# Rows of ones by a transfer, one store for three key parts, earlier loads of queries and keys in a four-layer Perceiver kernel

## What was changed

The rows of ones are copied by one transfer on SyncE from a small tile of ones, where GpSimd wrote them. The key parts in DRAM are laid out as head, dimension, part, row in place of head, part, dimension, row, and the three parts of a key tile leave in one transfer. SyncE loads the queries (in layer 3 both stacks) while keys are split, after the second key tile, where ScalarE issued these loads at the start of the attention block. In layers 2 and 3 the buffers of the key stacks exist already during the split, and SyncE loads the stacks of heads 0 and 1 behind key tiles 10 and 11 (items 11 and 12 of 18); their ones are copied first of all. In layer 2 the sixteen late value tiles are then all spread over the first sweep.

```diff
@@ -84,6 +84,7 @@
         self.ctxT = sb("ctxT", [P, DT, S])
         self.ident16 = sb("ident16", [P, P], BF16)
         self.adder = sb("adder", [P, 32])
+        self.unit_rows = sb("unit_rows", [ROWS_T, BANK], BF16)
         self.ahead = None
         self.early = None
         self.areas = [sb("area0", [P, AREA]), sb("area1", [P, AREA])]
@@ -1399,11 +1400,56 @@
     row = 0
     for parts in (3, 2, 1):
-        eng.dma_start(dst[row:row + parts * HD, :], kd[h, 0:parts, :, :]).then_inc(*landed.step(16))
+        eng.dma_start(dst[row:row + parts * HD, :], kd[h, :, 0:parts, :].rearrange("d p s -> p d s")).then_inc(*landed.step(16))
         row += parts * HD
 STACK_DMAS = 3
+class Keys:
+    def __init__(self, core, ks, kd, ring):
+        self.core, self.ks, self.kd, self.ring, self.fetched = core, ks, kd, ring, 0
+        self.ones_landed = core.counter("ones_landed")
+        self.landed = [core.counter(f"stack_in{i}") for i in range(ring)]
+        self.since = [c.count for c in self.landed]
+    def fetch(self, sp):
+        h = self.fetched
+        stack_keys(sp, self.of(h), self.kd, h, self.landed[h % self.ring])
+        self.fetched += 1
+    def of(self, h):
+        return self.ks[:, h % self.ring, :]
+    def arrived(self, h):
+        return self.landed[h % self.ring].reached(16 * STACK_DMAS * (h // self.ring + 1), since=self.since[h % self.ring])
+    def ones(self, sp):
+        rows = self.ks.shape[0] - STACK
+        sp.dma_start(self.ks[STACK:STACK + rows, :, :].rearrange("p r (c b) -> p (r c) b", b=BANK),
+                     self.core.unit_rows[0:rows, :].unsqueeze(1).to_broadcast([rows, self.ring * S // BANK, BANK])
+                     ).then_inc(*self.ones_landed.step(16))
+    def ones_in(self):
+        assert self.ones_landed.count > 0
+        return self.ones_landed.sem, self.ones_landed.count
+class Queries:
+    def __init__(self, core, qd, copies):
+        self.qd, self.copies, self.landed = qd, copies, core.counter("queries_in")
+    def fetch(self, sp):
+        for qs in self.copies:
+            stack_queries(sp, qs, self.qd, self.landed)
+    def all_in(self):
+        return self.landed.sem, self.landed.count
 def start_context(core, sp, src):
@@ -1416,7 +1462,13 @@
     core.context_in = landed.sem, landed.count
-def split_columns(core, jobs, values):
+def stores_by(i, ring):
+    return 16 * (i // ring + 1 + (PARTS - 1) * (i % ring < DT))
+def split_columns(core, jobs, values, queries, keys):
@@ -1449,7 +1501,7 @@
                     act.wait_ge(*made.reached(i + 1))
                     if i >= RING:
                         act.wait_ge(*rest.reached(i - RING + 1))
-                        act.wait_ge(*stored[r].reached(16 * PARTS * (i // RING)))
+                        act.wait_ge(*stored[r].reached(stores_by(i - RING, RING)))
                     src = core.bank[i % 4][:, 0:width]
                     nc.scalar.activation(full[:, r, 0:width], src, ACT.Identity, bias=bias)
                     nc.scalar.activation(part[:, 0, r, 0:width], src, ACT.Identity, bias=bias).then_inc(*whole.step())
@@ -1473,12 +1525,25 @@
             @block.sync
             def _(sp):
+                keys.ones(sp)
+                landed = lambda i: stored[i % RING].reached(stores_by(i, RING))
+                half = DT + (len(items) - DT) // DT
                 for i, (_, store, j, width, _) in enumerate(items):
                     sp.wait_ge(*rest.reached(i + 1))
-                    for k in range(PARTS):
-                        sp.dma_start(store(k, j), part[:, k, i % RING, 0:width]).then_inc(*stored[i % RING].step(16))
+                    for dst, src in store(j, part[:, :, i % RING, 0:width]):
+                        sp.dma_start(dst, src).then_inc(*stored[i % RING].step(16))
+                    if i == DT + 1:
+                        for q in range(DT):
+                            sp.wait_ge(*landed(q))
+                        queries.fetch(sp)
+                    if i == half + 1:
+                        for k in range(half - RING, half):
+                            sp.wait_ge(*landed(k))
+                    if i > half and keys.fetched < EARLY:
+                        keys.fetch(sp)
                 for c in stored:
                     sp.wait_ge(c.sem, c.count)
+                sp.wait_ge(*queries.all_in())
 def project_columns(core, w, srcT, width):
@@ -1502,6 +1567,9 @@
 FEW = 6
 WAITING = 10
 LATE = 16
+RING = 5
+LARGEST_RING = 4
+EARLY = 2
 class Values:
...
@@ -1554,16 +1622,14 @@
     QUAD = 4
     GROUPS = ST // QUAD
     STEPS = NH * GROUPS
-    RING = 5
     AFTER = 4
     LEAD = PER_HEAD + AFTER + 2
-    stack_in = [core.counter(f"stack_in{i}") for i in range(RING)]
-    shifted, weighed, mixed, scored, topped, best, parted, turned, placed, out_, ones_in = (core.counter(x) for x in (
-        "shifted", "weighed", "mixed", "scored", "topped", "best", "parted", "turned", "placed", "put", "ones_in"))
-    queries_in = core.counter("queries_in")
-    waiting, rest = values.early + WAITING, LATE - WAITING
+    shifted, weighed, mixed, scored, topped, best, parted, turned, placed, out_ = (core.counter(x) for x in (
+        "shifted", "weighed", "mixed", "scored", "topped", "best", "parted", "turned", "placed", "put"))
+    here = keys.fetched > 0
+    waiting = values.early + (0 if here else WAITING)
+    rest = ST - waiting
     with core.scratch() as sb:
-        ks = sb("ks", [STACK + ROWS_M, RING, S], BF16)
         pT = sb("pT", [P, 2, QUAD * T])
         strips = sb("strips", [P, NH, T])
         pm, m = sb("pm", [P, 2, TT, CUT]), sb("m", [P, 2, TT])
@@ -1571,23 +1637,23 @@
         with core.block() as block:
             @block.sync
             def _(sp):
-                for h in range(NH):
-                    if h == 1:
-                        sp.wait_ge(*queries_in.reached(16 * SLOTS))
+                for h in range(keys.fetched, NH):
                     if h >= RING:
                         sp.wait_ge(*shifted.reached((h - RING + 1) * GROUPS))
-                    stack_keys(sp, ks[:, h % RING, :], kd, h, stack_in[h % RING])
+                    keys.fetch(sp)
+                    if h == 0:
+                        keys.ones(sp)
             @block.tensor
             def _(pe):
                 def rows(r):
                     h, t, c = r // PER_HEAD, r // CUT % TT, r % CUT
                     if r % PER_HEAD == 0:
-                        pe.wait_ge(*stack_in[h % RING].reached(16 * STACK_DMAS * (h // RING + 1)))
+                        pe.wait_ge(*keys.arrived(h))
                     if r >= 2:
                         pe.wait_ge(*topped.reached(r - 1))
                     nc.tensor.matmul(core.bank[4 + r % 2], qs[0:STACK, h, t * P:(t + 1) * P],
-                                     ks[0:STACK, h % RING, c * BANK:(c + 1) * BANK], start=True, stop=True).then_inc(*scored.step())
+                                     keys.of(h)[0:STACK, c * BANK:(c + 1) * BANK], start=True, stop=True).then_inc(*scored.step())
                 def turn(h):
                     pe.wait_ge(*parted.reached(h + 1))
...
@@ -1624,7 +1690,6 @@
                 for v in range(values.early, waiting):
                     values.make(pe, v, banks=(2, 3))
-                pe.wait_ge(*queries_in.reached(16 * SLOTS))
                 for r in range(LEAD):
                     if r == PER_HEAD + AFTER:
                         turn(0)
...
@@ -1668,8 +1732,6 @@
             @block.gpsimd
             def _(pool):
                 chain = Chain(pool, core.counter("pool_chain"))
-                nc.gpsimd.memset(ks[STACK:STACK + ROWS_M, :, :], 1.0).then_inc(*ones_in.step())
-                pool.wait_ge(*ones_in.reached(1))
                 for h in range(NH):
                     pool.wait_ge(*best.reached(h + 1))
                     if h >= 1:
@@ -1770,29 +1832,45 @@
             oT = sb("oT", [P, NH // GROUP, T])
         layer_norm(core)
-        def store_k(j, i):
+        def store_k(i, parts):
             f, c = divmod(i, S // BANK)
-            return kd[f * 8:(f + 1) * 8, j, :, c * BANK:(c + 1) * BANK]
-        def store_q(j, f):
-            return qd[j].rearrange("d h q -> h d q")[f * 8:(f + 1) * 8]
+            return [(kd[f * 8:(f + 1) * 8, :, :, c * BANK:(c + 1) * BANK].rearrange("h d p c -> (h d) p c"), parts)]
+        def store_q(f, parts):
+            return [(qd[j].rearrange("d h q -> h d q")[f * 8:(f + 1) * 8], parts[:, j, :]) for j in range(PARTS)]
         vp = sb("vp", [P, ST, VROW])
         values = Values(core, vp, w["v"], LATE)
-        heads(core, store_k, store_q, w, values)
+        qs = sb("qs", [STACK + ROWS_M, NH, T], BF16)
         with core.scratch() as sb2:
-            qs = sb2("qs", [STACK + ROWS_M, NH, T], BF16)
-            attention(core, oT, qs, qd, kd, values, scale)
+            copies = [qs[0:STACK]]
+            if attention is largest:
+                qt = sb2("qt", [STACK + ROWS_T, NH, T], BF16)
```

(86 more changed lines are left out.)

## What the kernel has to compute

```python
# each cross-attention, in outline; layer 0 normalises and rotates q and k,
# layer 1 normalises q and k per head, layers 2 and 3 add biases
q = split_heads(norm(x) @ Wq); k = split_heads(ctx @ Wk); v = split_heads(ctx @ Wv)
s = einsum("hqd,hkd->hqk", q, k) * scale      # 16 x 256 x 4096
# layer 3 keeps only the 32 largest scores of each row
x = x + merge_heads(softmax(s) @ v) @ Wo
```

## Baseline

| What | us |
|---|---|
| Time, median of 3 | 2213.94 |
| The profiled execution's own time | 2218.21 |
| Its span in the profile | 2216.4 |
| TensorE busy (share of the span) | 1796.9 (81%) |
| VectorE busy | 1324.5 (60%) |
| ScalarE busy | 1006.1 (45%) |
| GpSimd busy | 266.7 (12%) |
| One score product, layer 2 (L1589, mean) | 0.385 |
| One maximum of a score tile, layer 2 (L1687, mean) | 0.691 |

### Its profile

The page is one execution under the profiler, slowest core; times in us unless marked ns, Lnnn a source line. Parts: engine busy times, 40 slices in busy tenths (PEclk is TensorE's granted clock), DMA queues, the critical chain, the costliest instruction groups (busy, mean ns, idle before and its releaser), DMA issues. The chain is left out here.

```text
span 2216.4 us, 32661 instructions
## 1 busy us (share of the span) xinstructions
PE 1796.9 (81%) x11841; PEld 1057.7 (48%) x11884; DVE 1324.5 (60%) x3420; ACT 1006.1 (45%) x1539; POOL 266.7 (12%) x506
## 2 busy tenths in 40 slices
PE   4659998857489995499989999657689999956499
PEld 3534443536344444388754443324344444424388
DVE  4958885558578873422348886333478888627400
ACT  1426665414446671111245666212257777733232
POOL 2650000003320000000030000000212212200000
PEclk9879999778799995599989999678799999967599
DMA  4163320001452301154154220622622122000142
GB/s 129 50 139 62 70 46 11 11 19 32 123 98 58 71 3 48 52 201 157 45 148 84 58 58 1 212 88 84 145 41 44 30 44 44 1 3 1 65 164 81
DMA packets 97651, 156.38 MB, mean 71 GB/s; under 512 B 19669, under 2 KB 80936, under 8 KB 90859
## 3 DMA queue, kind: packets, MB, share of 16 engines
q1 hardware_dynamic: 96523, 150.28, 25.4%
q10 hardware_dynamic: 960, 3.93, 1.2%
HBM read 127.18 MB, written 27.00 MB: 70 GB/s over the span
## 5 line engine op out<-in xcount | busy, mean ns | idle before, releaser
L2366 DVE MAX8 I-17056cand<-psum 128x8 f32<-128x128 f32 x1024 | 233.2, 290 | 64.8 <-PE psum L2198 61.0
L1687 DVE TENSOR_REDUCE I-6512pm<-psum 128x1 f32<-128x512 f32 x256 | 172.3, 691 | 48.1 <-PE psum L1589 45.1
L1687 DVE TENSOR_REDUCE I-1128pm<-psum 128x1 f32<-128x512 f32 x256 | 172.4, 691 | 46.5 <-PE psum L1589 43.4
L1687 DVE TENSOR_REDUCE I-12258pm<-psum 128x1 f32<-128x512 f32 x256 | 172.3, 691 | 43.3 <-PE psum L1589 40.4
L1522 PE MATMUL psum<-area,ctxT 128*128 128x256 f32 x512 | 145.7, 423 | 36.8 <-PEq L98 35.3
L2282 ACT ACTIVATE I-17054penalty<-psum 128x1024 bf16<-128x1024 f32 x128 | 131.1, 1024 | 72.1 <-PE psum L2219 71.4
L1662 ACT ACTIVATE I-1126pT<-psum 128x1024 f32<-128x1024 f32 x128 | 131.0, 1024 | 62.6 <-PE psum L1612 62.1
L1662 ACT ACTIVATE I-12256pT<-psum 128x1024 f32<-128x1024 f32 x128 | 131.0, 1024 | 62.6 <-PE psum L1612 62.1
L1662 ACT ACTIVATE I-6510pT<-psum 128x1024 f32<-128x1024 f32 x128 | 131.0, 1024 | 62.6 <-PE psum L1612 62.1
L1522 PEld LDWEIGHTS psum<-area,ctxT 128*128 128x128 f32 x512 | 110.3, 218 | 70.5 <-issue 51.6
L2289 ACT ACTIVATE I-17055p<-psum 128x1024 f32<-128x1024 f32 x128 | 130.3, 1018 | 2.3 <-PE psum L2236 2.0
(11 more groups left out here) (649 smaller groups left out, 3316.8 us busy)
## 6 DMA issues: line engine op xcount, KB each, us to landing
I-15649up_w<-in_L_ffn_w SPq DMA_DIRECT2D x8, 1024.0 KB, 12.0
I-15650down_w<-in_L_ffn_w SPq DMA_DIRECT2D x8, 1024.0 KB, 12.4
I-30029up_w<-in_L_ffn_w SPq DMA_DIRECT2D x8, 1024.0 KB, 5.0
I-30030down_w<-in_L_ffn_w SPq DMA_DIRECT2D x8, 1024.0 KB, 7.5
I-10719up_w<-in_L_ffn_w1T SPq DMA_DIRECT2D x8, 896.0 KB, 4.7
I-10720gated_w<-in_L_ffn_w3T SPq DMA_DIRECT2D x8, 896.0 KB, 7.1
I-10721down_w<-in_L_ffn_w2T SPq DMA_DIRECT2D x8, 896.0 KB, 9.3
key_parts<-I-264part SPq DMA_DIRECT2D x48, 128.0 KB
```

The costliest lines, as they stand in the source:

```text
L1687: nc.vector.tensor_reduce(pm[:, h % 2, t, c:c + 1], core.bank[4 + r % 2], AX.X, ALU.max).then_inc(*topped.step())
L2366: last = nc.vector.max(ranks[:, c * IN_TILE + u, :], sets[:, u])
```

## Expected

It took TensorE's waits and filler work between key split and attention in four layers as what the change could shorten, steady loops unchanged; 13.8 + 5 + 2.5 + 6 - 2 = 25 us saved, giving 2188 us, range 2180 to 2198.

## Measured

The edit hardly moved the run time (+0.45%).

The changed kernel takes 2227.44 us (median of 7 runs, 2219.75 to 2232.98) against 2214.14 us (7 runs, 2213.11 to 2222.35): ratio 1.0045, 95% interval 1.0025 to 1.0066. It is slower, where 2188 us was forecast. The profiled execution took 2227.44 us with a span of 2225.6 us, 9.2 us over that of before.

The account below looks back on a forecast made before the run.

Parts of the forecast that it names:

- Scores can start when layer 3's block does, about 13.8 us: Layer 3, start of attention: ones come by early transfer, queries and two key stacks are there already; 13.8 us gained.
- Sixteen value tiles between the score products, about 5 us less in layer 2: Layer 2, block start to first shifted product: sixteen value tiles among 22 score products, 25.6 us instead of 30.8.
- Only the wait for queries goes in layers 0 and 1, about 2.5 us: Layers 0 and 1, attention start: memset already off the path, only TensorE's query wait goes; 2.5 us for both.
- One store instead of three saves 6 us of drain: Behind each layer's last key tile: SyncE issues less, saving 1 to 2 us of the 5.4 us drain, 6 in all.
- Query loads between the stores, and key loads that share the engines with them, cost 2 us of stalls: Splits: SyncE issues 6 or 12 query loads between key stores, key loads share engines with stores; 2 us lost.
- The way to slower that was named: Key splits: slow merged store fills ring of part tiles, 0.7 us on each of 64 tiles, about 2232 us; slower 0.03.

## Review

### Why the prediction was wrong

The main cause of the slowdown is the new layout of the key parts as the loads meet it. A head's three loads of 48, 32 and 16 rows read one unbroken block of DRAM rows each before; now they have three parts, two parts or one part outermost, and at the start of layer 1's scores two or three packets are in flight (93% of the time from 616 to 640 us), where before it was 16 or more (98% of the time from 618 to 630 us). With the loads cut into six of 16 rows each, and everything else as changed, the kernel took 2174.97 us in place of 2227.44 us. With the layout alone put into the kernel before, it took 2235.6 us against 2216.56 us for the kernel before beside it. From 616 to 640 us the DMA moved 71 GB/s, with a share of 0.21 of the engines (3.4 of 16), where it was 131 GB/s and 0.68. Three packets in flight go with the load of three parts and two with that of two; the load of one part shows as one short burst of up to 17 packets for each head.

The stages of the two profiles add up as follows; the split is the block that makes queries and keys and stores them, the attention the block behind it. The splits of layers 2 and 3 grew by 30.8 us and the attentions of layers 0 and 1 by 9.6 us; the attentions of layers 2 and 3 fell by 22.2 us and the splits of layers 0 and 1 by 10.5 us. That leaves 7.7 us more. The two steps that failed are those that priced the loads at their old speed, the third and the fifth below.

**Scores can start when layer 3's block does, about 13.8 us:** this was right. With the memset off the path, layer 3's attention became 13.7 us shorter.

**Sixteen value tiles between the score products, about 5 us less in layer 2:** this was right in kind and too small; layer 2's attention became 8.5 us shorter. From the block's start to the first shifted product it was 22.4 us, not the 25.6 us summed from 1.06 us a value tile and 0.39 us a score product. The 0.39 us is a product's recorded length, but the next instruction starts before it ends: in this passage after, a score product starts at 1175.15, a value tile at 1175.37 and the next score product at 1176.23, so that they cost 0.22 and 0.86 us where the granted clock is 1.00. Over the whole passage the clock was 0.87, and the first two value tiles, at a clock of 0.50, took 1.70 us each; the 1.06 us came from a stretch of layer 0 at 0.83.

**Only the wait for queries goes in layers 0 and 1, about 2.5 us:** this failed. It took the key loads as they were. TensorE waited 5.6 us for the first stack in layer 0, and in layer 1 7.1 us for the first and 3.0 us for the second, and the two attentions became 2.2 and 7.4 us longer. In the 24 us window near the start of layer 1's scores the mean granted clock was 0.80 (stretches at 1.00 and at 0.50), where it was 1.00 before; the wait of 7.1 us ended 3 us ahead of this window and the one of 3.0 us lay in it. With the loads cut into 16 rows the two attentions were 2.9 and 4.8 us shorter than before.

**One store instead of three saves 6 us of drain:** this was right in direction, for another reason. The splits of layers 0 and 1 became 4.2 and 6.3 us shorter, but not by merging: with the new layout and still three stores they were 4.1 and 5.6 us shorter.

**Query loads between the stores, and key loads that share the engines with them, cost 2 us of stalls:** this is the step that turned the sign. The loads of the second head held SyncE for 8.20 us in layer 2, five key stores came late, ScalarE stood 7.80 us in layer 2 and 15.6 us in layer 3 for slots of the ring, and the splits grew by 14.0 and 16.8 us. With the loads cut into 16 rows these splits were 47.5 and 51.1 us, against 48.7 and 49.2 before. With the new layout and no early loads they were 47.0 and 47.3 us, so the early loads, cut this way and with merged stores, cost some 0.5 and 3.9 us there: for such loads the allowance would have been too small by about 2 us, not by 29.

**The way to slower that was named** (the merged store is slow and the ring of parts runs full) had the right place and the wrong transfer. The ring did run full, but behind loads; with the new layout alone, all four splits became shorter.

The error was to look at the layout from the stores alone. The diff shows both sides of the tensor, and the load's new pattern stood in its first lines; it was costed at its old speed. The steady loops hide the difference: there the loads need only 0.79 MB (96 rows of 8 KB) every 12.6 us (layer 1's score products before run from 616.1 to 818.0 us for 16 heads), 62 GB/s, just under the 66 to 71 GB/s that the windows of layer 1 show after.

### What to carry to other kernels

When a buffer between two transfers is laid out anew, write down for each transfer on either side its outermost dimension, and look in the profile at the DMA share and GB/s of a stretch in which it runs as fast as it can, not in a steady loop that hides it. Here three and two parts outermost went with three and two packets in flight, and one unbroken block with 16 (shares of 0.21 and 0.68 from 616 to 640 us). The slow loads did most of their harm where they stood in a queue ahead of stores that free a ring (30.8 us in two splits, against 9.6 us in two attentions), so an earlier load was only as good as its pattern. Try the layout by itself: here the change was worth some 40 us once its key loads kept all engines busy (a share of 1.04 from 600 to 616 us; 2174.97 against 2216.56 us), and the way the load was cut decided whether that showed.

### What was not expected of the hardware

The layout sped up the stores as it slowed the loads: put alone into the kernel before, it made the four splits 4.1, 5.6, 1.7 and 1.9 us shorter. In the packet records of layer 2's split, packets of 1 KB were most often in flight 8 at once in the old layout, where eight heads stand outermost in a store, and the DMA was kept busy near that level all the time (7 to 9 at once for 82% of the time from 1110 to 1130 us); in the new layout, with merged stores, it was 16 to 18 (37% of the time from 1110 to 1124 us after), with pauses between tiles (none in flight for 34%). The windows of the split before, in layers 2 and 3, show the level:

```profile
1110.00:1130.00 20.00, 20.00 (x62) 11.59 (x61) 14.59 (x26) 11.99 (x23) 0.00 (x0) 1.00 0.50 157
1552.00:1572.00 20.00, 20.00 (x63) 11.60 (x62) 14.62 (x25) 12.14 (x24) 0.00 (x0) 1.00 0.50 157
```

A share of 0.50 is 8 engines. With the early loads kept, but the old layout and three stores to a tile put back, the kernel took 2200.33 us, and the splits of layers 2 and 3 were 5.2 and 9.9 us longer than before. This fits stores that only just kept up in the old layout, so that loads put among them had no room; no run shows that apart from the rest. Against that kernel, the one with the new layout, merged stores and key loads of 16 rows is shorter by 3.8, 6.0, 6.4 and 8.0 us in the four splits, 24.2 us in all, of 25.4 us between their medians (2200.33 and 2174.97). In layers 0 and 1, where no key loads lie among the stores, that is about what the layout alone gave (4.1 and 5.6 us); in layers 2 and 3 stores and loads both differ, and their parts stay open.

More engines did not help in proportion. From 616 to 640 us, a key packet of 8 KB took 0.31 us (median) with two or three in flight after and 0.69 us with 16 before; an estimate from these, 16 / 0.69 against 3 / 0.31, is 2.4 times as much and not five times. The rates are of that order: 71 GB/s in this window after, 197 GB/s before from 618 to 630 us, where the engines were all busy (share 1.04), and 148 GB/s with loads of 16 rows in the first 16 us of layer 1's scores (0.88 us a packet). So the six loads of 16 rows are not as fast as the old three were; why is not shown.
